# A drain of GpSimd behind each 16 of a chunk's 64 gathers, in a graph attention with experts beside it

### What is the reference?

```python
def _forward(x, edge_index, W_gat, att_src, att_dst, b_gat, ln_gamma, ln_beta, W1, b1, W2, b2):
    Bc, Nc, Dc = x.shape
    M = Bc * Nc
    x_flat = x.reshape(M, Dc)
    h = (x_flat @ W_gat).reshape(M, HEADS, NUM_EXPERTS)
    ...
    a_src = (h * att_src).sum(-1)
    a_dst = (h * att_dst).sum(-1)
    e = jax.nn.leaky_relu(a_src[src] + a_dst[dst], negative_slope=0.2)
    e_max = jax.ops.segment_max(e, dst, num_segments=M)
    ee = jnp.exp(e - e_max[dst])
    denom = jax.ops.segment_sum(ee, dst, num_segments=M)
    alpha = ee / (denom[dst] + 1e-16)
    msg = h[src] * alpha[:, :, None]
    agg = jax.ops.segment_sum(msg, dst, num_segments=M).reshape(M, HEADS * NUM_EXPERTS) + b_gat
    scores = _layernorm(agg, ln_gamma, ln_beta).reshape(M, HEADS, NUM_EXPERTS).mean(1)
    ...
    for ei in range(NUM_EXPERTS):
        g = jnp.where(topk_i == ei, w, 0.0).sum(-1)
        hh = jax.nn.gelu(x @ W1[ei] + b1[ei], approximate=False)
        out = out + g[..., None] * (hh @ W2[ei] + b2[ei])
    return out
```

### What does the change do?

Behind every sixteenth gather of a chunk GpSimd gets a drain, an instruction that holds the engine until what it was given before is finished. There are four in each of the 16 chunks, 64 in all; the last of each four stands behind the chunk's last gather.

```diff
     EX, MH, R, GC = 4, 16, 24, 64
-    TE, YB = 4, 3
+    TE, YB, GB = 4, 3, 16
...
                 for j in range(GC):
                     pool.indirect_dma_start(g[:, s, j, :], None, k.G,
                                             bass.IndirectOffsetOnAxis(ap=idx[:, s, j:j + 1], axis=0)).then_inc(g_in[s], 16)
+                    if j % GB == GB - 1:
+                        pool.drain()
```

### What did one profiled run look like?

The page is one execution under the profiler, slowest core; times in us unless marked ns, Lnnn a source line. Parts: engine busy times, 40 slices in busy tenths (PEclk is TensorE's granted clock), DMA queues, the critical chain, the costliest instruction groups (busy, mean ns, idle before and its releaser), DMA issues. The chain is left out here.

```text
span 10941.5 us, 123202 instructions
## 1 busy us (share of the span) xinstructions
PE 6788.2 (62%) x26564; PEld 4905.6 (45%) x26565; DVE 4692.2 (43%) x10894; ACT 2943.2 (27%) x6917; POOL 5713.7 (52%) x6146
## 2 busy tenths in 40 slices
PE   8577777777777877757886455554444645445441
PEld 4355555555555765536774344342333423223221
DVE  6576666666666666655554111111111301212025
ACT  4344444444444111111111232332323201101000
POOL 2255555555555126665554666666666554554642
PEclk9788888888888977877888666666666767667665
DMA  3455555655655332225553333333323411111114
GB/s 129 148 172 167 172 169 171 171 172 171 173 168 169 100 107 76 72 69 153 151 153 112 97 103 105 102 98 88 88 86 88 135 22 33 37 28 40 23 33 154
DMA packets 668184, 1232.84 MB, mean 113 GB/s; under 512 B 168780, under 2 KB 417024, under 8 KB 667891
## 3 DMA queue, kind: packets, MB, share of 16 engines
q0 software_dynamic: 296176, 717.44, 24.2%
q1 hardware_dynamic: 344261, 473.72, 13.7%
q10 hardware_dynamic: 27580, 39.79, 1.0%
HBM read 1087.91 MB, written 150.62 MB: 113 GB/s over the span
## 5 line engine op out<-in xcount | busy, mean ns | idle before, releaser
L970 POOL DMA_INDIRECT e_kv<-KV,e_idx x1712 | 1626.5, 950 | 1360.6 <-PE e_psA L1087 773.6
L2558 POOL DMA_INDIRECT s_x<-XN,s_idx x1712 | 1627.0, 950 | 589.9 <-issue 519.6
L2958 POOL DMA_INDIRECT t_g<-G,t_idx x1024 | 972.4, 950 | 894.6 <-DMA PG<-t_g 537.8
L1646 POOL DMA_INDIRECT SD<-o_pay,o_pos x880 | 930.8, 1058 | 649.5 <-DVEq L46 322.5
L2616 PE MATMUL s_psA<-s_x,s_oh 128*128 128x257 f32 x1712 | 698.8, 498 | 873.9 <-DVE NS L2653 636.5
L2653 DVE TENSOR_TENSOR NS<-s_psA,NS 128x257 f32 x856 | 364.5, 426 | 2019.9 <-DMA hold<-T3D 1290.7
L1071 PE MATMUL e_psQ<-QA,e_oht 128*128 x3424 | 1029.9, 453 | 135.9 <-issue 135.9
L3099 PE MATMUL t_psY<-t_w,t_H 128*128 128x256 f32 x1600 | 508.2, 446 | 720.3 <-issue 695.3
L2616 PEld LDWEIGHTS s_psA<-s_x,s_oh 128*128 128x128 f32 x1712 | 389.6, 244 | 1072.4 <-issue 983.8
L1071 PEld LDWEIGHTS e_psQ<-QA,e_oht 128*128 128x128 f32 x3424 | 740.5, 225 | 284.4 <-issue 158.2
L3052 DVE TENSOR_TENSOR t_y<-t_psY,t_b 128x512 f32<-128x512 f32 x100 | 67.9, 690 | 1599.1 <-DMA G<-m_g 1195.6
(11 more groups left out here) (593 smaller groups left out, 12044.0 us busy)
## 6 DMA issues: line engine op xcount, KB each, us to landing
o_dbf<-DBF SPq DMA_DIRECT2D x128, 512.0 KB
f_w<-in_L_ffn_Wd_dram SPq DMA_DIRECT2D x57, 1024.0 KB
e_relb<-REL SPq DMA_DIRECT2D x107, 512.0 KB
o_dlo<-DLO SPq DMA_DIRECT2D x128, 256.0 KB
e_kv<-KV,e_idx POOLq DMA_INDIRECT x1712
s_x<-XN,s_idx POOLq DMA_INDIRECT x1712
YD<-t_y ACTq DMA_DIRECT2D x50, 512.0 KB
h_yt<-YD SPq DMA_DIRECT2D x10, 2560.0 KB
```

Source lines behind the costliest of these rows:

```text
L970: pool.indirect_dma_start(kv[:, s, t, :], None, k.KV, bass.IndirectOffsetOnAxis(ap=idx[:, s, t:t + 1], axis=0)).then_inc(kv_in[s][g], 16)
L1646: pool.indirect_dma_start(self.k.SD, bass.IndirectOffsetOnAxis(ap=self.pos[:, s, j:j + 1], axis=0), self.pay[:, s, j, :], None).then_inc(s ...
L2558: pool.indirect_dma_start(x[:, s, t, 0:C], None, k.XN2, bass.IndirectOffsetOnAxis(ap=idx[:, s, t:t + 1], axis=0)).then_inc(x_in[s], 16)
L2958: pool.indirect_dma_start(g[:, s, j, :], None, k.G, bass.IndirectOffsetOnAxis(ap=idx[:, s, j:j + 1], axis=0)).then_inc(g_in[s], 16)
```

### How fast was the old version?

| | before |
|---|---|
| median of 3 runs | 10947.46 us |
| the profiled execution's own time | 10943.08 us |
| its span in the trace | 10941.5 us |
| mean granted clock of TensorE | 0.764 |
| TensorE busy | 6788.2 us (62%) |
| GpSimd busy | 5713.7 us (52%) |
| VectorE busy | 4692.2 us (43%) |
| ScalarE busy | 2943.2 us (27%) |
| DMA | 113 GB/s over the span |

### Did it help?

Change in run time: -3.3%.

With the drains the kernel takes 10597.35 us, the median of 4 runs, beside 10949.09 us before. The ratio is 0.9671, with an interval from 0.9638 to 0.9704: 3.3% faster. Of the four executions, 10617.29, 14814.28, 10564.65 and 10577.4 us, the one of 14814.28 us was disturbed; it counts in the median and not in the ratio. The profiled execution took 10617.29 us, its span is 10615.7 us and its mean granted clock 0.774.

The account below looks back on a forecast made before the run. The prediction took a loop through GpSimd and TensorE to set the pace; 64 drains of 0.6 us add 38 us, nearly all on the path: 10947 + 38 = 10985 us, range 10860 to 11080 us.

Parts of the forecast that it names:

- The loop: GpSimd's gathers, PG's store, softmax and TensorE's expert products set the pace together: 80 us gathers plus 45.6 us waiting per chunk.
- what lengthens them lengthens the period: Next softmax seems to wait for the gathers' end, so longer gathers lengthen the 125.3 us chunk period; drains add 38 us.
- The windows that the prediction stood on: TensorE's matmuls per 10 us in a chunk: 38 early, 3 later on, 47 once GpSimd had stopped.
- for most of the gathers: TensorE makes the expert products slowly during most of a chunk's gathers, 3 matmuls in 10 us, so the softmax comes late.
- the rival: Pauses keep TensorE from slowing in the gathers, experts finish early, PG wait goes: about 10450 us; chance of faster 0.28.
- don't help it: GpSimd's existing idle gaps of 0.3 us between gathers don't support the idea that pauses keep TensorE fast.
- The other side: Faster outcome: the 537.8 us GpSimd waited for PG go almost whole, about 10450 us; a fifth relieved, about 10880 us.
- A drain was sized at 0.6 us: Each GpSimd drain costs one or two more 0.3 us gaps, estimated 0.6 us; 64 make 38 us, nearly all on the path.

### Why was the prediction wrong?

The change was forecast to cost 0.35%, at 10985 us with a range from 10860 to 11080, and it made the kernel 3.3% faster, at 10597.35 us.

The main cause: GpSimd, which issues a gather each 1.25 us without a rest, slows TensorE to a matmul each 2.80 us for most of a chunk, and the pauses of the drains, 2.55 us for each 16 gathers, largely keep it from getting there: the second product of a group of experts takes 40 us in the median, in place of 89 us. That product had 695.3 us of idle time on TensorE that no wait explains, and has 81.7 us. With that GpSimd's wait for the store of PG went from 537.8 to 57.3 us. That the pause does it, and not the drain, is shown by a kernel without any drain in which GpSimd fills a spare tile behind each 5 gathers: the same pace, 1.41 us for a gather, 102.9 us of such idle time, and a ratio of 0.9656. By what path the gathers slow TensorE stays open.

- **The loop was read rightly.** The prediction held that a chunk's gathers wait for a store, this for a softmax, and this for the expert products that TensorE makes too slowly while GpSimd gathers. The period of 125.3 us was 80 us of gathers and 45.6 us of waiting; with the change it is 94.2 us, nearly all gathers and pauses.
- **The step that failed: "what lengthens them lengthens the period".** It took the slow TensorE as a fixed companion of the gathers, ending when they end. It depends on how densely they are issued. At 1.25 us a gather TensorE is slow for most of the chunk; at 1.41 us, 13% more, it is quick for most of each group, and the group is done before the gathers are. The windows that the prediction stood on had the sign in them: 38 matmuls in 10 us with the gathers already at work. A slowdown that begins late, here 24 to 26 us after a chunk's first gather, and lasts 6.5 to 10 us beyond the last, looks like one that builds up, and what builds up can be kept low by rests. The forecast read these windows as slow "for most of the gathers" and did not ask why not for all.
- **The argument against the rival was no argument.** It held that the usual gaps of 0.3 us "don't help it", and so gave faster a chance of 0.28. But these gaps, 0.30 of each 1.25 us, are part of the pace at which TensorE goes slow; they say nothing of what a pause on top of them does. Small ones do little: 1.4 us behind each 16 gathers, made by a wait for their landing, and 1.7 us, made by two fills of a spare tile, gave ratios of 0.9937 and 0.9941, and a drain of 3.2 us behind each 32 gave 0.9961. With these at 6 to 8% of the time and the drains behind each 16 at 11.3%, the gain sets in somewhere between. The other side's time of 10450 us was the 537.8 us gone at the price of 38 us of drains.
- **A drain was sized at 0.6 us and takes 2.55 us.** 64 of them are 163 us, all on GpSimd's path. That is why of some 480 us of waiting saved only 324 us are left: the wait for PG fell by 480.5 us, issue idle rose by 130.3 us (in the 355.3 us of before lies one wait of 47.1 us that is no issue gap), and the gathers' busy time rose by 26.2 us.

### What carries over to other kernels?

When an engine slows beside another's stream of instructions, look at when the slowdown begins and ends against that stream. A late start and a late end suggest that something fills up, and then a small rest on an engine that is itself on the path can pay for itself: here 163 us of pauses bought back 480 us of waiting. Size the rest by its share of the time, on top of the gaps that are there anyway, and make it often (behind each 5 or 16 gathers; behind 32 it was nearly worthless), and try it with any instruction of known length before putting it down to a drain.

### What did the runs show of the hardware?

- In the slow stretches of the kernel before, TensorE starts a weight load or a matmul each 1.40 us, at a granted clock of 0.50, the lower level of 1.2 GHz. The clock is not what makes it slow: a matmul of this form takes 0.59 us there and 0.38 us in the fast stretch, and 2.21 us between two of them are idle time. The gaps also begin before the clock falls: one of 1.47 us stands before a matmul, at 9754.19 us, that still takes 0.38 us.
- The load of the DMA engines at that moment doesn't explain it. Their share is 0.13 in a slow window (9780 to 9790 us) and 0.27 in a quick one (9820 to 9830 us). And in a window of the kernel before that begins 5 us after the end of 128 gathers, nothing moves, GpSimd has nothing to do, and TensorE is still slow (a backlog of earlier transfers isn't excluded by that):

```profile
9680.00:9690.00 10.00, 2.86 (x5) 1.14 (x4) 0.00 (x0) 0.00 (x0) 0.00 (x0) 0.50 0.00 0
```

- Signals between engines seem to be late, and before TensorE's own instructions are. VectorE's adds, which take the experts' second product off PSUM, each need 16 of its 1600 matmuls, and by 9752.7 us TensorE's timeline has 42, more than two adds' worth. VectorE was free since 9724 us, as the 40.01 us of idle time in its row say, and yet (the releaser of the second row is long past):

```profile
9764.00 0.69 DVE L3052 TENSOR_TENSOR t_y<-t_psY,t_b 128x512 f32<-128x512 f32 x1 [40.01 <-issue]
9808.80 0.69 DVE L3052 TENSOR_TENSOR t_y<-t_psY,t_b 128x512 f32<-128x512 f32 x1 [44.11 <-DMA G<-m_g]
```

- The second add comes 44.8 us after the first, 16 slow matmuls of 2.80 us, although its own matmuls had long been recorded, and it waits for nothing else. The first comes 20.6 us after the product's first matmul (9743.39 us), though its 16 matmuls had been recorded within 3.6 us (it also waits for an old store of y). In the kernel with the drains the product that starts at 9439.92 us has its first add 3.8 us later:

```profile
9443.69 0.69 DVE L3054 TENSOR_TENSOR t_y<-t_psY,t_b 128x512 f32<-128x512 f32 x1 [22.95 <-PE t_psY L3101]
```

- In the stretch of 128 gathers from 9513.2 us on, ScalarE's Gelus, each of which needs TensorE's first product, came every 1.72 us until 9538.10 us, and then ever later. The last matmuls of the product had been recorded by 9552.5 us:

```profile
9549.54 2.95 PE L3089 MATMUL t_psH<-t_xT,t_w 128*128 128x512 f32 x4 [4.32 <-ACT t_H L3074]
...
9559.30 0.69 ACT L3074 ACTIVATE t_H<-t_psH,t_b 128x512 f32<-128x512 f32 x1 [9.81 <-DMA X<-m_xb]
9570.50 0.69 ACT L3074 ACTIVATE t_H<-t_psH,t_b 128x512 f32<-128x512 f32 x1 [10.51 <-DMA X<-m_xb]
```

- So 29 us into those gathers something was late already, while TensorE's own matmuls, once released, still ran 0.22 us apart at 58 us. Which part is shared by GpSimd's gathers, TensorE's instructions and the signals stays open; no run here looks at it. The Trainium skill's page "DMA: Bandwidth & Descriptors", section "SWDGE vs HWDGE vs iDMA", says that the descriptors of GpSimd's DMAs are computed by its own cores and appended to rings; whether this writing takes part is not shown by any run. The Trainium skill's page "NOTIFIC — the notification-queue block", section 7.1, says that the block that records the engines' events holds its producers back rather than lose a record within itself. That could make engines late too, and every execution timed here was a recorded one, so no run tells the two apart, nor whether the gain is there when nothing is recorded.
